# A transformer block on eight cores: image patches as the stationary operand, one product per group, the shared rows' part moved behind group 0, and every engine's list written out anew

**Profile.** How to read it: one execution, slowest core, us unless ns; L and a number is a source line. 1 busy time by engine, 2 the same in 40 slices (tenths; PEclk the granted TensorE clock), 3 DMA queues, 4 the chain that set the end, 5 groups by cost and what they waited for, 6 DMA issues and landing times.

```text
span 106.6 us, 1725 instructions; the slowest of 8 cores (101.4 to 106.6 us)
## 1 busy us (share of the span) xinstructions
PE 89.1 (84%) x567; PEld 51.8 (49%) x567; DVE 64.1 (60%) x232; ACT 39.6 (37%) x115; POOL 33.0 (31%) x66
## 2 busy tenths in 40 slices
PE   5999799899999997973699899999996679997600
PEld 2583466667735775732333465546352524374400
DVE  5835824703670374499874595388689976236572
ACT  0526221710143547701234668165664231121310
POOL 7103320000060438995002501000300524067660
PEclk9999999999999999999656999999999955555555
DMA  2969100000000044433333200000000000000001
GB/s 47 216 185 304 41 0 0 0 6 0 0 3 0 14 101 107 111 83 83 89 89 91 62 8 0 8 0 6 0 0 0 3 0 0 0 0 12 0 12 26
DMA packets 7034, 4.55 MB, mean 43 GB/s; under 512 B 2220, under 2 KB 6761, under 8 KB 7026
## 3 DMA queue, kind: packets, MB, share of 16 engines
q1 hardware_dynamic: 5842, 3.52, 12.9%
q10 hardware_dynamic: 576, 0.62, 2.4%
q0 software_dynamic: 608, 0.31, 1.2%
HBM read 2.11 MB, written 0.14 MB: 21 GB/s over the span
## 4 chain that ended last, share of the span: by engine, by line
PE 55%; DVE 20%; ACT 9%; DMA 7%; issue 5%; POOL 2%; SPq 0%; DVEq 0%; POOLq 0%
PE bank L1478 7%; DMA tokw_sb<-in_tokw 5%; PE bank L1732 4%; PE bank L1738 3%; PE bank L1761 3%; PE bank L1835 3%; PE bank L1775 2%; DVE mx L1200 2%; DMA qstack<-mpartsT 2%; PE bank L1844 2%; ACT probs L701 2%; PE bank L1505 2%; PE bank L1543 2%; PE bank L1520 2%; PE bank L1828 2%
## 5 line engine op out<-in xcount | busy, mean ns | idle before, releaser
L595 POOL TENSOR_TENSOR rs<-var,half_neg 128x4 f32<-128x4 f32 (+1 forms) x8 | 9.3, 1171 | 23.2 <-DVE var L1301 19.1
L1478 PE MATMUL bank<-idle 128*128 128x512 bf16 x33 | 13.9, 559 | 1.2 <-DVE idle L973 1.2
L834 ACT ACTIVATE pT<-bank 128x512 f32<-128x512 f32 x16 | 9.2, 590 | 7.2 <-PE bank L1738 7.2
L627 POOL DMA_DIRECT2D kstack<-parts x16 | 8.3, 530 | 4.6 <-ACT parts L793 4.5
L1200 DVE TENSOR_REDUCE mx<-bank 128x4 f32<-128x512 f32 (+1 forms) x12 | 8.0, 684 | 2.4 <-PE bank L1713 2.3
L595 POOL TENSOR_TENSOR rstd<-var,half_neg 128x4 f32<-128x4 f32 x4 | 4.0, 1010 | 16.5 <-DVE var L1029 10.0
L1732 PE MATMUL bank<-masks_sb 128*128 128x512 bf16 x16 | 7.1, 444 | 0.2 <-DMA qstack<-mpartsT 0.2
L1738 PE MATMUL bank<-qstack,kstack 99*128 99x512 bf16 (+1 forms) x16 | 7.1, 446 | 0.0
L1709 PE MATMUL bank<-kstack,qstack 96*128 96x64 bf16 (+1 forms) x64 | 5.0, 214 | 2.4 <-DMA qstack<-parts 1.2
L1478 PEld LDWEIGHTS bank<-idle 128*128 128x128 bf16 x33 | 3.6, 127 | 6.2 <-issue 4.5
L649 POOL DMA_DIRECT2D qstack<-mpartsT x3 | 1.8, 614 | 13.7 <-ACT mpartsT L827 13.7
(11 more groups left out here) (245 smaller groups left out, 200.9 us busy)
## 6 DMA issues: line engine op xcount, KB each, us to landing
qstack<-parts SPq DMA_DIRECT2D x24, 66.0 KB, 2.6
k<-in_c SPq DMA_DIRECT2D x1, 522.5 KB
masks_f<-in_masks SPq DMA_DIRECT2D x1, 264.0 KB, 3.0
kstack<-parts POOLq DMA_DIRECT2D x16, 16.5 KB, 2.4
text<-in_txt ACTq DMA_DIRECT2D x2, 128.0 KB, 5.3
tokw_sb<-in_tokw ACTq DMA_DIRECT2D x1, 224.0 KB, 3.3
tokw_sb<-in_tokw SPq DMA_DIRECT2D x1, 192.0 KB, 5.0
kA<-in_ca SPq DMA_DIRECT2D x1, 136.0 KB, 5.7
```

Of the source, the lines that this page charges most:

```text
L595: return pool.tensor_tensor(rs, var, half_neg[0:rows, 0:n], ALU.pow)
L627: pool.dma_start(kstack[b][in_stack(i)], parts[b][0:P:2, part, QH:PCOLS]).then_inc(keys_in[b], 16)
L834: act.activation(pT[b % 2][:, n, :], banks[2 + n % 2][:, :], ACT.Exp).then_inc(s_ex, 1)
L1478: pe.matmul(bank[:, :], idle[:, 0:P], idle[:], start=True, stop=True)
```

**Old kernel.**

| what | value |
|---|---|
| median of 3 runs | 108.26 us (107.24 to 108.36) |
| the profiled execution's own time | 108.4 us |
| span of its slowest core (core 2), first to last instruction | 106.6 us |
| spans of the eight cores | 101.4 to 106.6 us |
| TensorE products busy | 89.1 us, 84% of the span |
| TensorE weight loads busy | 51.8 us, 49% |
| VectorE busy | 64.1 us, 60% |
| ScalarE busy | 39.6 us, 37% |
| GpSimd busy | 33.0 us, 31% |

**Reference program.**

```
h = gelu(einsum('bnk,kd->bnd', patches(x), weight) + bias)      # 4 tokens of 64 a sample
h = concatenate([h, txt], axis=1)                               # 132 x 64
h = h + attention(layernorm(h), Wq, Wk, Wv)
h = h + ffn(layernorm(h), ...)
# ffn: sx = x @ hl_w; q (4 experts), k, v of each of 4 heads; causal softmax(q k^T) v;
#      gates over experts, residual (row n of a head comes from sample n), layernorm,
#      two small layers with relu, layernorm, a softmax gate over heads
```

**Modification.** It does five things.

- Patches. The 16 pixel columns of one group (`xs2[:, g, i, :]`, now laid out on the host) are the stationary operand, and the 64 columns of the weights move. There is one product for each group, `conv(g, a, b)`, and it can be cut in two. The result already has the tokens on the partitions; the bias is one more product of a row of ones with the bias row. `tokT`, its turn and its copy are gone. All token steps are done per group.
- Loads. The text of group 0 and the early constants are issued from ScalarE's queue first; group 1's text and all later constants wait on SyncE until both halves of the weights are there.
- The shared rows' part (group 1: `norm1`, `turn_tokens`, `make_z`, `make_v`, `scores` and what follows) stands behind `project(3)`, that is, behind the heads of group 0. `gather4` moves from GpSimd to VectorE. The gathers of `h1` on SyncE stand ahead of the stacks.
- `C_PLAN`, `WARM`, `C_WARM` and the row functions are gone; each engine's list is written out in full in a new order. ScalarE's automatic table loads are now 6 in place of 2 (one ahead of the first square, one for each of the two `tok_gelu`, one ahead of `exps(0)`, one where `load_exp` stands, and one with `load_gelu`, which is last in the list).
- Fillers. `fill(n, bank)` issues products 128 columns wide in place of 512: 44 ahead of the patches, 36 of them in one piece, then between one and 24 in most waits.

```diff
-            for i in range(PW2):
-                mm = pe.matmul(banks[7][0:D, 0:TK], tokw_sb[:, i, :], xs2[:, :, i:i + HSTEP * (NTOK - 1) + 1:HSTEP],
-                               start=(i == 0), stop=(i == PW2 - 1))
+            def conv(g, a, b):
+                for i in range(a, b):
...
+                    pe.matmul(conv_out(g), xs2[:, g, i, :], tokw_sb[:, i, :],
+                              start=(i == 0), stop=False)
+                if b == PW2:
+                    pe.wait_ge(s_k64, 16)
+                    pe.matmul(conv_out(g), w("ones")[0:1], w("tok_row")[0:1], start=False, stop=True).then_inc(s_conv, 1)
-            act.activation(tokT[:], banks[7][0:D, 0:TK], ACT.Gelu, bias=w("tok_b")).then_inc(s_ka, 1)
-            act.activation(tok[:], banks[7][0:TG, P:P + GROUPS * D].rearrange("p (g d) -> p g d", g=GROUPS), ACT.Copy).then_inc(s_ka, 1)
+            def tok_gelu(g):
+                act.wait_ge(s_conv, g + 1)
+                act.activation(tok[:, g], conv_out(g), ACT.Gelu).then_inc(s_ka, 1)
-            def keep_warm(n, bank):
-                    pe.matmul(bank[:, :], idle[:, 0:P], idle[:], start=True, stop=True)
+            def fill(n, bank):
+                    pe.matmul(bank[:, 0:P], idle[:, 0:P], idle[:, 0:P], start=True, stop=True)
-    "turn1": (17.53, 19.1, 21.22, 26.05),
-WARM = {'inputs': 7, 'text_keys': 5, 'token_norm': 0, 'token_queries': 2, 'probs': 0, 'ones': 0, 'token_probs': 1, 'attended': 6, 'norm2': 0, 'heads': 3, 'parts': 2, 'shared_token_probs': 2, 'tail': 0, 'maxima': 0}
```

More of the change, by code:

```diff
@@ L159 @@
 M4 = Marks("high rest mid low")
[L162 to L174 removed]
+KP = Marks("xT z v")
+KV = Marks("ns xc sq var xn xTe xTo xTt ze zo v blk")
 KPG = Marks("scores turn av turn2 hl")
@@ L936, in last_row @@
[L936 to L955 removed]
+            load_front()
@@ new lines, in _ @@
+            square1(0)
+            tok_gelu(0)
+            turned(0)
+            z_out(0)
+            v_out(0)
+            exps(0)
+            probs_turned(0)
+            probs_turned4(0)
+            tok_probs(0)
+            tok_gelu(1)
+            tok_turned(0)
+            square2(0)
+            load_exp()
+            tok_square2(0)
+            turned2(0)
+            square1(1)
+            tok_xn2_turned(0)
+            sx_out(0)
+            tok_sx(0)
+            high(0)
+            high(1)
@@ L956, in _ @@
+            mid(0)
+            high(2)
+            turned(1)
+            high(3)
+            z_out(1)
+            mid(1)
+            tok_probs(1)
+            mid(2)
+            mid(3)
+            v_out(1)
+            values_out()
+            tail_queries(0)
             exps(1)
-            split(2)
-            values_out()
+            tok_turned(1)
             probs_turned4(1)
-            tok_probs(1)
+            exp_tail(0)
+            tail_probs(0)
+            m_out(0)
+            tail_queries(1)
@@ new lines, in _ @@
+            minus_rows()
+            ones_rows()
+            center1(0)
+            variance1(0)
+            widen_gmat()
+            norm1(0)
+            tok_center(0)
+            tok_variance(0)
+            token_ones()
+            tok_norm(0)
+            tok_keys(0)
+            maxima(0)
+            tok_queries(0)
+            gather4(0)
+            tok_values(0)
+            tok_max(0)
+            tok_blocks(0)
+            add_h1(0)
+            center2(0)
+            ffn_weights()
@@ new lines, in _ @@
+            variance2(0)
+            tok_h1(0)
+            tok_center2(0)
+            norm2(0)
+            tok_variance2(0)
+            center1(1)
+            tok_center(1)
+            tok_norm2(0)
+            query_weights()
+            variance1(1)
+            ffn_tables()
+            masks_bf()
+            tok_variance(1)
+            norm1(1)
+            residual_weights()
+            tok_norm(1)
+            take_rest(0)
+            take_rest(1)
+            tok_keys(1)
+            take_rest(2)
@@ new lines, in _ @@
+            fill(2, banks[6])
+            turn4(0)
+            fill(2, banks[6])
+            tok_scores(0)
+            weigh(0)
+            fill(11, banks[5])
+            conv(1, TAPS_A, PW2)
+            fill(3, banks[5])
+            tok_turn(0)
+            fill(3, banks[5])
+            tok_weigh(0)
+            fill(3, banks[5])
+            residual_weights()
+            fill(24, banks[5])
+            turn2(0)
+            fill(2, banks[5])
+            ffn_tables()
+            fill(1, banks[5])
@@ new lines, in _ @@
+            pass1(2, 0)
+            pass1(2, 1)
+            pass2(0, 3)
+            tail_turn(2)
+            weigh_b(0)
+            pass1(2, 2)
+            tail_weigh(2)
+            fill(1, banks[5])
+            pass2(1, 0)
+            fill(3, banks[5])
+            pass2(1, 1)
+            pass1(3, 0)
+            tail_scores(3)
+            turn_max(2)
+            pass2(1, 2)
+            turn_out(0)
+            pass2(1, 3)
+            pass1(3, 1)
+            turn2(1)
+            tok_turn2(1)
@@ new lines, in _ @@
+            tail_turn(3)
+            pass1(3, 2)
+            weigh_b(1)
+            tail_weigh(3)
+            pass2(2, 0)
+            residuals()
+            pass2(2, 1)
+            turn_out(1)
+            turn_out(TAIL_TILE)
+            pass2(2, 2)
+            pass2(2, 3)
+            turn_max(3)
+            weigh_b(2)
+            pass2(3, 0)
+            pass2(3, 1)
+            pass2(3, 2)
+            fill(3, banks[5])
+            turn_out(ROW_TILES[2])
+            pass2(3, 3)
```

978 lines of the change are left out of this document (470 added, 508 removed).

**Predicted.** No engine alone was taken to bound the kernel, but a chain of handoffs in which TensorE's pace counts most. 108.4 - 2.4 (front) - 3.9 (body) - 2.7 (tail) = 99.4 us, range 94.0 to 105.5.

**Outcome.** Faster: a run takes 7.8% less time than it did.

| | us |
|---|---|
| before | 108.41 median of 10 runs (107.24 to 112.07) |
| after | 100.2 median of 10 runs (98.6 to 101.74) |
| ratio after to before | 0.922, 95% interval 0.904 to 0.939 |
| profiled execution of after | time 98.6, span 96.8 (core 6) |
| spans of its eight cores | 92.7 to 96.8 |

The forecast was 99.4 (range 94.0 to 105.5). The medians, here and in the experiments, are over all runs; the ratios and their intervals compare only the fast ones, in which neither half of the chip lagged behind the other at a lower clock, and there are few of these. The profiled execution is the fastest of the ten. In all executions of after the fastest core had 92.6 or 92.7 us, and the slowest, which sets the time, 96.8 to 99.9, at the lowest or nearly the lowest granted clock.

A forecast was written before the change was run, and what follows sets the result against it.

The forecast's parts named there:

- The text first: Group 0's text, issued first, lets the first norm end at 8.65 us against 10.99 before: 2.3 us gained.
- T0: Start of `project(0)`, where front ends and body begins: 34.3 us before on core 2, forecast 31.9.
- The patches: New patch products take 0.12 us a pass at 1.2 GHz, 0.06 at 2.4: 3.2 and 1.6 us a group.
- The front: Kernel start to `project(0)`: between 25.2 and 37.3 us by clock, taken as 31.9, a gain of 2.4 us.
- Tables: Three more table loads on ScalarE in the front, 3.8 us, lie in waits and add 0 on the path.
- The body: From `project(0)` to the last masking: VectorE bounds, 44.2 us in place of 48.1, a gain of 3.9.
- The tail: Last masking to end of span: `turn_out` first and alternating steps give 21.5 us against 24.2, a gain of 2.7.
- B: All cores hold 2.4 GHz nearly all the way, gaining in front, body and tail: 92.4 us, chance 0.12.
- C: The body gains nothing, as stacks and VectorE's fixed order only move the waits: 103.3 us, chance 0.10.
- A: In the front one core stays at 1.2 GHz to the heads: 104.8 us, chance 0.17.
- D: At the start the text is no earlier and the front gains nothing: 101.8 us, chance 0.04.
- E: Slower: narrow fillers don't raise the clock, which stays down through samples 0 and 1: 113.7 us, chance 0.07.

The follow-up runs named there:

- the two body experiments: Changed kernel with 20 more narrow fillers on TensorE, or five more memsets on VectorE, in the body's second half: medians 99.25 and 98.26 us.
- the tail edit: Changed kernel with 12 narrow fillers in place of 1 ahead of `c_turn1(2)`: 96.36 us median (94.7 to 98.46).

**Why the prediction was right, and where it was wrong.**

The time was 100.2 against 99.4, inside the range; the chance of 0.88 for faster was given to what came. By its steps:

- **The text first.** Right: the first norm was forecast to end at 8.65 and ended at 8.77 on every core. Its price, 2.3 us, is borne out by issuing it last (2.6 us on the norm, at least 2.5 on T0).
- **The patches.** Right in size: a group's 26 passes take 1.62 us at 2.4 GHz and 2.95 at 1.2, forecast 1.6 and 3.2. The 0.12 a pass was too much, since 1.49 us divided by twelve counts the end of the last product too. The 14 passes ahead of those twelve took 1.70 us, so two passes more are 0.21. The old ones on core 2 before and the new ones on core 5 after, both at 1.2 GHz:

```profile
4.28 1.70 PE L1488 MATMUL bank<-xs,tokw_sb 128*64 128x32 f32 x14
```

```profile
7.19 2.95 PE L1523 MATMUL bank<-tokw_sb,xs 128*16 128x64 f32 x26
```

From the start of one pass to the start of the next it is 0.107 us in both. The 1.0 us a group estimated from the Trainium skill (TensorE: Matmul & The Clock Gate, LDWEIGHTS) for 16 stationary columns in place of 64 isn't seen; that estimate held only if the load were the bound, and the moving columns doubled at the same time.
- **The front.** Mis-sized. At 2.4 GHz throughout T0 was put at 25.2 and is 26.7 to 26.9: `scores(0)` came at 12.44 in place of 11.7, the last 0.30 of it a wait for VectorE's copy of the turned tokens (`k_xnT`), 24 fillers ended 0.4 us behind the norm ahead of `turn2(0)`, and from there to T0 it took 3.4 us, not 2.9. That wait was named as the sign that the whole is wrong; it was there, small, and the fillers were worth far more than it cost (without them T0 was 30.9 to 32.9 on seven cores). The larger miss is the slow end: I went over half of the way to 37.3, as 44 narrow fillers seemed little more than the seven wide ones. In the profiled execution all eight cores had 2.4 GHz by `scores(0)` (0.72 us each), and T0 of the slowest was 28.5, not 31.9. It gained 5.8 us in place of 2.4.
- **Tables.** Right: the pair around `tok_gelu(1)` costs nothing on the path; the load ahead of `exps(0)` wasn't tried alone, but on core 2 it ended at 13.14, and `exps(0)` waited for VectorE's maxima until 13.63.
- **The body.** Wrong, at "so 5.1 of the 9.4 us of waits are left and VectorE bounds". Its own sign fired: VectorE idle over 7 us (7.6). The walk weighed VectorE's 27.6 us of work against 37.0 and left out TensorE's 32.2 in the same row, which was more. TensorE is busy for 33.9 of 34.4 us; that it is the bound, the two body experiments show for the last 18.3 of these, and for the 16.1 ahead of them it is read from its busy time (15.7 by the trace) alone. The gain was 1.9 us on core 2 and 1.3 on core 6, not 3.9; by the kernel before with narrow fillers (47.0, and 45.8 on the core that held its clock) the order brings at most 0.8 of it.
- **The first row maximum.** Forecast at T0 + 10.5, measured T0 + 11.8, later than the 11.1 before: TensorE was busy 10.94 of these 11.80 us, and `maxima(1)`, which stands ahead on VectorE, waited 1.44 us for `scores(1)`.
- **The tail.** Right in size (21.5 and 21.5 us) by luck, for the reason was wrong. The walk gave the gain to `turn_out` being first and steps alternating. The old order with fillers in its waits takes 17.5 us, as the new one does, so at a high clock the order brings nothing: 17.5 where the clock is held, 19.3 to 21.3 on a core that falls on the way, where I had put 1.7 for the clock. At a low clock something else is in it: the new order without fillers took 19.6 on all eight cores, the kernel before 20.4 to 22.2. Whether that is the order or its own five wide fillers, no run here separates.

Of the rivals B has the clock right for single cores and for one execution of the tail edit, where all eight held it; its time of 92.4 was not reached even there (94.7), as the body that it put at 43.2 us takes 46.2. C's price fits the body best (it gained 1.3 of the 3.9), but its reason, waits that only move on VectorE, isn't what bounds it. A, D and E did not come. The chances were added up slightly wrong: by their own terms faster has 0.90 and slower 0.05.

The sum was close by luck, since the front's error (+3.4) and the body's (-2.6) nearly cancelled. I knew from the earlier trace rows that 5 us of the time were not in the list, and still gave 6.6 us of 9.0 to the order in body and tail. The experiments put it the other way round: fillers alone, put into the kernel before, bring about 6 of some 8 us, and the text's DMA and all else about 2 on top. The shares depend on what is added first, as without the fillers the new list brings 3.4 us by itself (105.92 against 109.33), and the fillers the rest.

**What to carry to other kernels.**

Before a new order of steps is credited, put fillers into the waits of the old one: here that alone gave a ratio of 0.941, and the whole change 0.922. With several cores, the fastest core of an execution tells what the list takes (92.6 or 92.7 us in every execution of the changed kernel), and the distance to the slowest mostly what the clock takes; edits of a few tenths are read on the first. Look for an idle stretch ahead of each fall: a wait of 0.65 us filled with 11 more products was worth about 2 us of the time. And a walk along one engine needs the others' busy share beside it: TensorE, busy for 98% of the stretch, bounded it where that was tested, though VectorE still had 7.6 us of waits.

**What the runs showed that I had not expected.**

- The granted clock fell behind a wait of 0.65 us, mostly some 2 us later, when TensorE was busy again, and on some cores of the same program only (8 of 56).
- Narrow and wide fillers of the same columns hold the clock alike (99.6 against 100.2 us).
- A 12 KB transfer issued at the same moment of the same program landed in 2.3 or in 4.3 us, and how many cores had the long one went with fillers 38 us ahead of it. The cause is open.
